# Order of TensorE's work within an LSTM step: second half of h turned early, its first two banks ahead of the last bank of the first half

**Trace summary.** The page is one execution under the profiler, slowest core; times in us unless marked ns, Lnnn a source line. Parts: engine busy times, 40 slices in busy tenths (PEclk is TensorE's granted clock), DMA queues, the critical chain, the costliest instruction groups (busy, mean ns, idle before and its releaser), DMA issues.

```text
span 1626.7 us, 33486 instructions
## 1 busy us (share of the span) xinstructions
PE 1471.6 (90%) x11845; PEld 1016.6 (62%) x11845; DVE 1041.7 (64%) x2530; ACT 628.4 (39%) x1721; POOL 251.4 (15%) x376
## 2 busy tenths in 40 slices
PE   3699999999499999989999999999999999888886
PEld 3544444444366666667888888887676776655554
DVE  7766666666477777775545455555676767655555
ACT  7700111011344444434434343343454545444443
POOL 0011111111112222241001101011111111111111
PEclk8799999999699999999999999999999999999999
DMA  5011111111887787877777777777888886566663
GB/s 220 21 40 52 52 52 39 52 52 61 315 322 291 285 303 285 293 277 270 292 271 282 270 272 277 272 283 262 296 291 291 296 300 214 192 205 221 212 207 129
DMA packets 103089, 350.41 MB, mean 215 GB/s; under 512 B 11534, under 2 KB 13590, under 8 KB 77456
## 3 DMA queue, kind: packets, MB, share of 16 engines
q1 hardware_dynamic: 103056, 350.02, 60.5%
HBM read 191.91 MB, written 157.29 MB: 215 GB/s over the span
## 4 chain that ended last, share of the span: by engine, by line
PE 54%; DVE 11%; DMA 5%; issue 3%; ACT 1%; SPq 1%; DVEq 0%; ACTq 0%
PE z L1453 25%; PE z L1441 7%; PE z L1442 7%; PE z L1449 7%; DMA e_step<-e_scratch 4%; PE z L1436 3%; DVE ht L1187 2%; DVE gates L1170 2%; PE p_b L1430 2%; DVE gates L1168 2%; PE p_s L1430 2%; DVE z_old L1152 1%; DVE z_old L1145 1%; DVE h L1180 1%; ACT gates L1025 1%
## 5 line engine op out<-in xcount | busy, mean ns | idle before, releaser
L1453 PE MATMUL z<-weights,ht 128*128 128x512 f32 x1904 | 507.8, 408 | 38.5 <-DVE ht L1187 31.0
L1453 PEld LDWEIGHTS z<-weights,ht 128*128 128x128 f32 x1904 | 343.6, 190 | 147.0 <-DVE ht L1187 58.8
L1025 ACT ACTIVATE gates<-z_old 128x384 f32<-128x384 f32 x304 | 156.6, 515 | 291.7 <-DVE z_old L1152 234.3
L1152 DVE TENSOR_TENSOR z_old<-z,z_old 128x512 f32<-128x512 f32 x176 | 112.5, 685 | 176.2 <-PE z L1453 176.2
L1441 PE MATMUL z<-lows,xt 128*128 128x512 f32 x512 | 205.7, 402 | 0.3 <-issue 0.3
L1442 PE MATMUL z<-weights,xt 128*128 128x512 f32 x512 | 200.4, 391 | 0.0
L535 PE MATMUL z<-k_part,u_parts 128*3 128x512 bf16 x2976 | 169.5, 379 | 1.5 <-ACT turned L334 1.5
L547 PE MATMUL z<-turned,v_parts 128*3 128x512 bf16 x2976 | 169.3, 379 | 0.1
L955 POOL TENSOR_TENSOR g_new<-g_old,ht 128x512 f32<-128x512 f32 x54 | 70.2, 1300 | 490.9 <-PE z L1453 490.9
L1030 ACT ACTIVATE gates<-cell 128x256 f32<-128x256 f32 x240 | 99.7, 416 | 115.7 <-DVE cell L1175 115.6
L1436 PE MATMUL z<-weights,xt 128*128 128x512 f32 x496 | 119.9, 395 | 10.9 <-DVE z_old L1145 10.9
(11 more groups left out here) (150 smaller groups left out, 1827.9 us busy)
## 6 DMA issues: line engine op xcount, KB each, us to landing
z_old<-z_scratch SPq DMA_DIRECT2D x88, 1024.0 KB, 4.8
z_scratch<-z_old SPq DMA_DIRECT2D x64, 1024.0 KB, 4.7
z_scratch<-w_raw SPq DMA_DIRECT2D x24, 1024.0 KB, 11.0
g_old<-g_scratch SPq DMA_DIRECT2D x88, 256.0 KB, 3.1
xt_scratch<-xt SPq DMA_DIRECT2D x32, 512.0 KB, 5.0
g_scratch<-g_new SPq DMA_DIRECT2D x56, 256.0 KB, 2.0
turned<-in_x_dram SPq DMA_DIRECT2D x8, 1024.0 KB, 11.8
e_step<-in_x_dram SPq DMA_DIRECT2D x32, 256.0 KB, 2.8
```

Of the source, the lines that this page charges most:

```text
L1025: nc.scalar.activation(gates[:, b, 0:3, :], opened[:, 0:3, :], ACT.Sigmoid)
L1152: dve.tensor_tensor(z_old[:, j, b, :, :], bank(b), z_old[:, j, b, :, :], ALU.add).then_inc(ph.pre_ready, 1)
L1453: last = pe.matmul(z[:, b, :], ht[:, j, k, :], columns(wh_hi, k, b), start=(starts and k == 0), stop=(k == HB - 1))
```

**Starting point.**

- time before, median of 3 runs: 1624.42 us (1621.5 to 1625.16)
- profiled execution, its own time: 1628.56 us
- span of that profile: 1626.7 us
- PE busy: 1471.6 us (90%)
- DVE busy: 1041.7 us (64%)
- ACT busy: 628.4 us (39%)
- PE share of the chain that ended last: 54%
- L1453 PE matmuls (recur), all passes: 1904, 507.8 us
- mean DMA share of 16 engines: 60.5%

**Computes.**

```python
x = x + sinkhorn(x, r, c)
xz = einsum('ntd,dk->ntk', x, Wx) + b
def step(carry, xz_t):
    prev_h, prev_c = carry
    z = xz_t + prev_h @ Wh
    ai, af, ao, ag = split(z, 4, axis=1)
    i, f, o, g = sigmoid(ai), sigmoid(af), sigmoid(ao), tanh(ag)
    next_c = f * prev_c + i * g
    next_h = o * tanh(next_c)
    return (next_h, next_c), next_h
out = x + scan(step)
```

**Change tried.** In `recur_all`, which passes 1, 3 and 4 call for the recurrent part of a step, TensorE now does half 0 of banks 0, 1 and 2, waits for half 1 of `ht`, does half 1 of banks 0 and 1, then half 0 of bank 3, then half 1 of banks 2 and 3. Before, half 0 of all four banks came first. Half 1 of h is turned behind half 0 of bank 1 in pass 1 (before: bank 2), behind bank 0 in pass 3 (before: bank 2), and behind bank 0 in pass 4 (as before). Pass 2 has its own function and isn't touched.

```diff
--- before.py
+++ after.py
@@ -1455,18 +1455,24 @@
                         if q == 1:
                             last.then_inc(ph.summed, 1)
 
-                    def recur_all(ph, s, j, turn_first=None, by_pe=HB, free=None, turn_after=2):
-
-                        pe.wait_ge(ph.ht_ready, ht_count(s, 0))
-                        for b in range(HB):
+                    def recur_all(ph, s, j, turn_first, by_pe=HB, free=None, turn_after=0):
+
+                        def first_half(b):
                             if b >= by_pe:
                                 free(b)
                             recur(ph, j, 0, b, starts=b >= by_pe)
+
+                        pe.wait_ge(ph.ht_ready, ht_count(s, 0))
+                        for b in range(HB - 1):
+                            first_half(b)
                             if b == turn_after:
                                 turn_first()
                         pe.wait_ge(ph.ht_ready, ht_count(s, 1))
-                        for b in range(HB):
-                            recur(ph, j, 1, b)
+                        recur(ph, j, 1, 0)
+                        recur(ph, j, 1, 1)
+                        first_half(HB - 1)
+                        recur(ph, j, 1, 2)
+                        recur(ph, j, 1, 3)
 
                     turn_x(0, 0)
                     pe.wait_ge(first.xt_hi_ready, 1)
@@ -1490,7 +1496,7 @@
                             turn_x(s + 2, j)
 
                     def first_step(s, i, j, xt=True):
-                        recur_all(first, s, j, lambda: turn_h(first, 1, first.h_ready, 2 * s))
+                        recur_all(first, s, j, lambda: turn_h(first, 1, first.h_ready, 2 * s), turn_after=1)
                         first_ahead(s, j, xt)
 
                     first_ahead(0, 0)
@@ -1565,7 +1571,7 @@
                         keep_warm(4)
                         turn_h(again, 0, h_from, h_count + 1)
                         recur_all(again, s, j, lambda: turn_h(again, 1, h_from, h_count + 2), 2,
-                                  lambda b: pe.wait_ge(pre_from, pre_count + b - 1), 0)
+                                  lambda b: pe.wait_ge(pre_from, pre_count + b - 1))
 
                     again_step(0, 0, 0, third.h_ready, 2 * L - 2, third.pre_ready, 4 * L - 4, third.pre_ready, 4 * L - 2)
                     again_step(1, 0, 1, again.h_ready, 0, again.gates_ready, 0, again.pre_ready, 0)
```

**Outcome.** The kernel now needs 0.81% less time.

The kernel after the change takes 1609.69 us (median of 4 runs, 1609.37 to 1611.0), before 1624.08 us in the same comparison (4 runs). The ratio is 0.9919, with a 95% interval of 0.9902 to 0.9935: about 13.2 us less (1624.08 x 0.0081), between 10.6 and 15.9. The two medians themselves lie 14.4 us apart.

What follows compares the result with a forecast made beforehand. TensorE was taken to bound passes 1 and 3, the chain through VectorE and ScalarE pass 4. The sum was 1624.4 - 14 (pass 3) - 1 (pass 1) = about 1609.5 us; predicted 1610 us, range 1604 to 1619.

Steps and rivals of the forecast that it cites:

- a stall behind the second turn: Pass 3: ten matmuls take 2.87 us, not 2.43; the earlier turn removes this 0.44 us a step, 14 us in 32 steps.
- The wait for half 0 of `ht`: Pass 3: TensorE's 0.62 us wait for this half stays after the change.
- half 1 of h would be formed just in time: Pass 3: h half 1 is formed at 1266.19, the earlier turn would start about 1266.36, just late enough.
- Banks 0 and 1 closing sooner: Pass 3: these banks close sooner, so h half 0 is not late; no size given.
- stall unchanged: Pass 1: the 0.38 us stall in ten matmuls stays, since one bank covers the copy before and after.
- a trade between the waits for the two halves: Pass 1: 0.45 us sooner where half 0 is late, 0.45 us lost where half 1 is; likeliest 1 us gained.
- Pass 4: As many matmuls stand ahead of bank 2's close, so the 0.84 us wait for h stays: 0 us.
- the way to the other side: DMA of z gives back pass 3's 14 us, pass 1 loses 0.45 us a step: about 1639 us; slower, chance 0.04.

**Why the prediction was right, and where a size was off.**

The main cause of the 13.2 us is pass 3: half 1 of h is turned behind the first bank instead of the third, two banks of half 0 instead of one run while VectorE writes that half to `ht`, and TensorE no longer stalls for it. With only the place of the turn changed in pass 3, and the banks in their old order, the kernel took 10.4 us less (8.1 to 12.8); with only the order of the banks changed there, and one bank of cover as before, 2.1 us less, and TensorE's weight loads waited for `ht` as often and as long as before (62 times, 40.2 us in pass 3; 31 times, 25.2 us after the change).

**Pass 3, a stall behind the second turn (forecast 0.44 us a step, 14 us in all).** The mechanism was right, the size too large: the step became 0.35 us shorter (8.93 to 8.59), pass 3 11.8 us in the profile, and 11.4 us in timed runs of the kernel in which it alone was changed. The forecast took all that ten matmuls needed above 2.43 us (2.87 us in the trace) for the stall. About 0.11 us of it stays when the copy has two or three banks of cover, with the same matmuls: it comes with the turn itself, not with the wait. The wait for half 0 of `ht`, said to stay, did (0.62 us). That half 1 of h would be formed just in time for the earlier turn held too: no wait of that turn is listed.

**Banks 0 and 1 closing sooner, so that h half 0 isn't late.** It isn't late, but the reason was not needed in pass 3: with the earlier turn alone, and the old order, h half 0 was formed 0.19 us ahead of its turn (1266.75 against 1266.94), and the step was as short (8.58 us). The order showed only at the end of the pass, where the last step took 8.17 us after the change and 8.60 with the earlier turn alone.

**Pass 1 (forecast: stall unchanged, a trade between the waits for the two halves, 1 us gained, at most 4).** The trade was as forecast: between 464 and 715 us TensorE's waits for half 0 fell from 11.4 to 6.8 us and those for half 1 rose from 7.6 to 11.0. The term was too small all the same: with pass 1 alone changed, the kernel took 3.4 us less (2.1 to 4.9). What it left out is TensorE's clock. Every fourth step VectorE waits for a DMA (2.78 us in one such step) before it forms half 1 of h, and TensorE waits for half 1 and then, in the next step, for half 0. In the four profiles with the old pass 1 the clock fell behind this pair of waits in 9 of 24 places, and each time the next step took 10.24 instead of about 8.9 us, 1.3 us more. In the two profiles with the new pass 1, where the second wait is 1.3 instead of 1.75 us, it fell in none of 12, though it fell once in another long step of each, behind a wait for half 1 of 2.43 and 2.02 us. One more step, behind a wait of about 4 us near the end of the pass in all six profiles, was 0.7 to 1.1 us shorter with the new pass 1, at a granted clock of 0.84 instead of 0.73 to 0.76. From the profile before to the one with pass 1 alone changed this makes 2 x 1.3 + 1.2 + 1.1 = 4.9 us, and the pass was 4.8 us shorter. Timed runs gave 3.4 us: the number of such steps differed between the profiles (2, 3, 2 and 2 with the same old pass 1), and single profiles can be that far off. That the shorter second wait kept the clock up fits the six profiles, but it isn't shown: no run changed the wait alone, and with waits of 1.54 and 1.73 us, in the profile with the earlier turn alone in pass 3, the clock stayed at 1.00.

**Pass 4 (forecast 0).** Right: its turn still waits 0.84 us for h behind VectorE's addition of bank 2, which closes as late as before; the pass took 202.38 and 202.43 us.

**DMA as the next limit (the way to the other side).** It didn't come. In the middle of pass 3 traffic rose with the shorter step from 286 to 298 GB/s, the mean DMA share from 0.86 to 0.89. One wait for it is new: ScalarE's cast of the old h (L1080) waited for its DMA 5 times in these 24 steps, 2.3 us in all, where before it never did. TensorE has no listed wait for it, and the steps stayed at 8.59 us.

So two sizes were off in opposite ways, pass 3 by about 2.5 us too much and pass 1 by about 2.5 us too little, and the sum of 1609.5 us fell on the measured 1609.69 us by luck, closer than its terms deserve.

**What to carry to other kernels.**

When an engine alternates with another through a small copy, look at what independent work stands between handing over and needing the result; here a bank of two matmuls (0.45 us) was too little for a hand-over of about 0.9 us (from the start of the turn at 1264.95 to the first weights of the half at 1265.85, in the kernel with the new order alone), and two banks were enough. Find such a stall by adding up the matmuls of a merged row (first length plus count times pitch) or in the waits of the weight loads; the busy share and TensorE's own waits hide it. Where two halves feed each other, moving work ahead of one wait puts it behind another, so count both, and then count what an idle stretch does to the clock of the step behind it.

**What the runs showed of the hardware that was not expected.**

- TensorE's clock fell in the midst of a busy pass. In pass 1 (mean granted clock of the stretch 0.98) single steps ran at a mean of 0.83 behind waits of 1.65 and 1.75 us that were 8 us apart, and the first step of pass 4, which has a wait of 2.17 us, ran at 0.74, 0.86 or 1.00 in the profiles of different kernels for the same instructions, and took 13.04, 11.93 or 10.34 us. The levels are 1.2 and 2.4 GHz, and a mean between 0.5 and 1 is a stretch that holds both. The Trainium skill ("TensorE: Matmul & The Clock Gate", "Part 1: The HAM clock gate") says that a gate lets the clock through at half or full rate by how busy the engine has lately been, and that the same kernel can differ from run to run in how many matmuls are slow. These runs agree on both points: the profiles show the clock falling behind waits, and 23 runs of the kernel before have mean granted clocks of 0.974 to 0.979.
- A matmul of 512 columns that comes first behind a turn costs more than its neighbours: in pass 3 after the change it took 0.314 us from its start to the next one's, where the others took 0.224 to 0.236. So 14 of them took 3.30 us on average to the next line's first instead of 14 x 0.227 = 3.18 us, and much the same (3.29 us) with three banks instead of two to cover the copy.
- A short stall of TensorE between two matmuls of one line was counted as busy: in pass 3 the recurrent matmuls went from 142.65 to 133.22 us of busy time, with the same 512 instructions at a granted clock of 1.00 in both, and TensorE's own listed waits for `ht` stayed at 31.0 us.
